# Smaller expert blocks with the weights as the moving operand, and attention values one tile at a time

## What was changed

SB goes from 256 to 128 and the 47 blocks become 79 places of 128 rows. In gate and up the transposed rows are now stationary and the weights move, 512 columns at a time, so h comes out with rows on the partitions and is transposed by TensorE (four matmuls against the identity, evicted by ScalarE) before the down product. The order on TensorE is gate, transposes of the last h, up, transposes of the next rows, down of the place before. Each place has three weight gathers (gate, up, down) in place of one, each with its own semaphore, and the row buffers are four deep. In attention the values of tile i-1 are taken in every step i, and the batches of other matmuls move to other steps. The tables of the router follow the new sizes.

```diff
-SB = 256
-NB = 47
-NT = SB // 128
-NS = NB * NT
+SB = 128
+NB = 79
+NS = NB
 NJ = T // SB + (T % SB > 0)
...
-    l0_wx = dt("l0_wx", [NE * 128, 12288], BF16, kind="ExternalInput").ap()
+    l0_wx = [dt(f"l0_w{c}", [NE * 128, 4096], BF16, kind="ExternalInput").ap() for c in "gud"]
...
                 if n == 4:
-                    batch = {0: (0, 4), 2: (4, 8)}
+                    batch = {1: (0, 4), 3: (4, 8)}
                 elif n == 8:
-                    batch = {0: (0, 4), 2: (4, 8), 4: (9, 13), 6: (13, 17)}
+                    batch = {1: (0, 4), 3: (4, 8), 5: (9, 13), 7: (13, 17)}
                 elif n == 12:
-                    batch = {0: (0, 4), 4: (4, 8), 6: (9, 13), 10: (13, 17)}
+                    batch = {1: (0, 4), 4: (4, 8), 7: (9, 13), 10: (13, 17)}
                 elif self.L:
-                    batch = {0: (0, 4), 4: (4, 8), 8: (9, 13), 12: (13, 17)}
+                    batch = {1: (0, 4), 5: (4, 8), 9: (9, 13), 13: (13, 17)}
                 else:
-                    batch = {0: (0, 4), 4: (4, 8), 10: (8, 13), 14: (13, 17)}
+                    batch = {1: (0, 4), 4: (4, 8), 9: (8, 13), 13: (13, 17)}
                 return batch.get(kc, (0, 0))
...
-        def g_w(g, b):
+        def g_w(g, b, c, last):
+
 
             wp = (b + 2) % 3
             if b == 0:
@@ -313,10 +314,10 @@
             elif b < 3:
                 g.wait_ge(e_u, 32)
             else:
-                g.wait_ge(m_d1, NT * (b - 2))
+                g.wait_ge((m_g, m_u, m_d1)[c], b - 2)
             off = bass.IndirectOffsetOnAxis(ap=idx[:, i_w + blk(b):i_w + blk(b) + 1], axis=0)
-            g.indirect_dma_start(w_buf[wp], None, l0_wx[:, :], off, bounds_check=NE * 128 - 1,
-                                 oob_is_err=False).then_inc(m_w[wp], 16)
+            g.indirect_dma_start(w_buf[wp][:, c * 4096:(c + 1) * 4096], None, l0_wx[c][:, :], off,
+                                 bounds_check=last, oob_is_err=False).then_inc(m_w[c][wp], 16)
 
         def g_x(g, b):
 
@@ -324,20 +325,18 @@
                 g.wait_ge(r_idx, 1)
                 for i in range(4):
                     g.wait_ge(a_xd[i], 16 * 4)
-            if b >= 2:
-                g.wait_ge(m_tr, NT * (b - 1))
-            for j in range(NT):
-                x0 = o_xt[b % 2] + j * 1024
-                c = i_x + NT * blk(b) + j
-                g.indirect_dma_start(a16t[:, x0:x0 + 1024], None, xn_d[:, :],
-                                     bass.IndirectOffsetOnAxis(ap=idx[:, c:c + 1], axis=0),
-                                     ).then_inc(m_x[b % 2], 16)
+            if b >= 4:
+                g.wait_ge(m_tr, b - 3)
+            c = i_x + blk(b)
+            g.indirect_dma_start(a16t[:, o_xt[b % 4]:o_xt[b % 4] + 1024], None, xn_d[:, :],
+                                 bass.IndirectOffsetOnAxis(ap=idx[:, c:c + 1], axis=0),
+                                 ).then_inc(m_x[b % 4], 16)
...
-                    g_w(g, 0)
-            g_x(g, 0)
-            g_w(g, 1)
-            g_x(g, 1)
-            g_w(g, 2)
-            for b in range(2, NB):
+                    for c in range(3):
+                        g_w(g, 0, c, last)
+            for b in range(3):
                 g_x(g, b)
-                if b + 1 < NB:
-                    g_w(g, b + 1)
+            for b in range(1, NB):
+                g_w(g, b, 0, last)
+                g_w(g, b, 1, last)
+                if b + 2 < NB:
+                    g_x(g, b + 2)
+                if b > 1:
+                    g_w(g, b - 1, 2, last)
+            g_w(g, NB - 1, 2, last)
             g_kv(g, atts[0])
...
-                for j in range(NT):
-                    n = NT * b + j
-                    y0 = (NT * blk(b) + j) * 128
-                    q.wait_ge(m_e0, n + 1)
-                    q.wait_ge(m_e1, n + 1)
-                    q.dma_start(out=y_d[y0:y0 + 128, :], in_=y_sb[j]).then_inc(m_yd[j], 16)
-                if b == 46:
-
-                    q.wait_ge(m_d1, NT * 47)
+                q.wait_ge(m_e0, b + 1)
+                q.wait_ge(m_e1, b + 1)
+                q.dma_start(out=y_d[blk(b) * 128:(blk(b) + 1) * 128, :], in_=y_sb[b % 3]).then_inc(m_yd[b % 3], 16)
+                if b == 76:
+
+                    q.wait_ge(m_d1, 77)
                     q.dma_start(out=a16t[:, 0:8192], in_=l0_sd[:, :]).then_inc(e_ldd, 16)
...
-        def t_tr(t, b, j):
-
-            n = NT * b + j
-            if j == 0:
-                t.wait_ge(m_x[b % 2], 16 * NT * (b // 2 + 1))
-            if n:
-                t.wait_ge(m_tv, n)
-                t.wait_ge(m_ts, n)
-            x0 = o_xt[b % 2] + j * 1024
+        def t_tr(t, b):
+
+            t.wait_ge(m_x[b % 4], 16 * (b // 4 + 1))
+            if b:
+                t.wait_ge(m_tv, b)
+                t.wait_ge(m_ts, b)
+            x0 = o_xt[b % 4]
             for hc in range(NHC):
                 i = t.matmul(pb[4 + hc // 4][:, hc % 4 * 128:hc % 4 * 128 + 128],
                              a16t[:, x0 + hc * 128:x0 + hc * 128 + 128], cst16[:, B_ID:B_ID + 128],
                              start=True, stop=True)
             i.then_inc(m_tr, 1)
 
-        def t_gu(t, b):
-
-            w = w_buf[(b + 2) % 3]
-            t.wait_ge(m_tv, NT * (b + 1))
-            t.wait_ge(m_ts, NT * (b + 1))
-            t.wait_ge(m_w[(b + 2) % 3], 16 * (b // 3 + 1))
+        def t_gate(t, b):
+
+            wp = (b + 2) % 3
+            t.wait_ge(m_tv, b + 1)
+            t.wait_ge(m_ts, b + 1)
+            t.wait_ge(m_w[0][wp], 16 * (b // 3 + 1))
+            if b:
+                t.wait_ge(m_si, b)
+            for hc in range(NHC):
+                x0 = o_xf[b % 2] + hc * 128
+                i = t.matmul(pb[0], a16t[:, x0:x0 + 128], w_buf[wp][:, hc * 512:hc * 512 + 512],
+                             start=(hc == 0), stop=(hc == NHC - 1))
+            i.then_inc(m_g, 1)
+
+        def t_up(t, b):
+            wp = (b + 2) % 3
+            t.wait_ge(m_w[1][wp], 16 * (b // 3 + 1))
+            if b >= 2:
+                t.wait_ge(m_h, b - 1)
+            for hc in range(NHC):
+                x0, w0 = o_xf[b % 2] + hc * 128, 4096 + hc * 512
+                i = t.matmul(pb[2 + b % 2], a16t[:, x0:x0 + 128], w_buf[wp][:, w0:w0 + 512],
+                             start=(hc == 0), stop=(hc == NHC - 1))
+            i.then_inc(m_u, 1)
+
+        def t_ht(t, b):
+
+            t.wait_ge(m_h, b + 1)
+            if b:
+                t.wait_ge(m_ht, b)
             for ic in range(4):
-                n = 4 * b + ic
-                if n >= 2:
-                    t.wait_ge(m_h, n - 1)
-                for hc in range(NHC):
-                    x0 = o_xf[b % 2] + hc * SB
-                    i = t.matmul(pb[n % 2][:, 0:SB], w[:, hc * 512 + ic * 128:hc * 512 + ic * 128 + 128],
-                                 a16t[:, x0:x0 + SB], start=(hc == 0), stop=(hc == NHC - 1))
-                i.then_inc(m_g, 1)
-                for hc in range(NHC):
-                    x0 = o_xf[b % 2] + hc * SB
-                    w0 = 4096 + hc * 512 + ic * 128
-                    i = t.matmul(pb[2 + n % 2][:, 0:SB], w[:, w0:w0 + 128],
-                                 a16t[:, x0:x0 + SB], start=(hc == 0), stop=(hc == NHC - 1))
-                i.then_inc(m_u, 1)
-                if ic < 2 and b:
-                    t_dn(t, b - 1, ic)
-                if ic >= 2 and b + 1 < NB:
-                    t_tr(t, b + 1, ic - 2)
-
-        def t_dn(t, b, j):
-
-            w = w_buf[(b + 2) % 3]
-            n = NT * b + j
-            if j == 0:
-                t.wait_ge(m_h, 4 * (b + 1))
+                h0 = o_h[b % 2] + ic * 128
+                i = t.matmul(pb[1][:, ic * 128:ic * 128 + 128], a16t[:, h0:h0 + 128],
+                             cst16[:, B_ID:B_ID + 128], start=True, stop=True)
+            i.then_inc(m_hp, 1)
+
+        def t_dn(t, b):
+
+            wp = (b + 2) % 3
+            t.wait_ge(m_ht, b + 1)
+            t.wait_ge(m_w[2][wp], 16 * (b // 3 + 1))
             for half in range(2):
-                if n:
-                    t.wait_ge(m_e0 if half == 0 else m_e1, n)
+                if b:
+                    t.wait_ge(m_e0 if half == 0 else m_e1, b)
                 for ic in range(4):
-                    h0 = o_hb[b % 2] + ic * SB + j * 128
-                    w0 = 8192 + ic * 1024 + half * 512
-                    i = t.matmul(pb[6 + half], a16t[:, h0:h0 + 128], w[:, w0:w0 + 512],
+                    h0, w0 = o_ht[b % 2] + ic * 128, 8192 + ic * 1024 + half * 512
+                    i = t.matmul(pb[6 + half], a16t[:, h0:h0 + 128], w_buf[wp][:, w0:w0 + 512],
                                  start=(ic == 0), stop=(ic == 3))
                 i.then_inc(m_d0 if half == 0 else m_d1, 1)
...
-            for j in range(NT):
-                t_tr(t, 0, j)
+            t_tr(t, 0)
             for b in range(NB):
-                t_gu(t, b)
-            for j in range(NT):
-                t_dn(t, NB - 1, j)
-
```

(195 more changed lines are left out.)

## The program it belongs to

```python
xn = layernorm(x)                        # layer 0
s = attention(xn, Wq, Wk, Wv, Wo)        # 16 heads of 64, 4 kv heads, rope, no mask
tidx, tw = route(xn)                     # 4 of 16 experts for each row
# each expert: (silu(x @ g.T) * (x @ u.T)) @ d.T, inner width 512
routed = einsum("te,teh->th", combine(tidx, tw), experts(xn))
x = x + s * silu(routed + shared(xn))    # shared expert: inner width 1024
xn = layernorm(x)                        # layer 1
s = attention(xn, W_qkv, W_out)          # 16 heads of 64, causal
x = x + s * silu(mlp(xn))                # dense MLP, inner width 3072
```

## Baseline

| | |
|---|---|
| median of 3 runs | 2,890.21 us (2,812.95 to 2,966.37) |
| profiled execution, its own time | 2,820.65 us |
| its span, slowest core (7) | 2,818.8 us |
| spans of the 8 cores | 2,725.7 to 2,818.8 us |
| mean granted clock, core 7 | 0.957 |
| TensorE busy | 2,419.6 us (86%) |
| ScalarE busy | 1,152.7 us (41%) |
| VectorE busy | 1,085.8 us (39%) |
| GpSimd busy | 366.5 us (13%) |
| DMA | 246.48 MB, mean 87 GB/s |

### One profiled run, no edit

How to read it: one execution, slowest core, us unless ns; L and a number is a source line. 1 busy time by engine, 2 the same in 40 slices (tenths; PEclk the granted TensorE clock), 3 DMA queues, 4 the chain that set the end, 5 groups by cost and what they waited for, 6 DMA issues and landing times.

```text
span 2818.8 us, 43684 instructions; the slowest of 8 cores (2725.7 to 2818.8 us)
## 1 busy us (share of the span) xinstructions
PE 2419.6 (86%) x15178; PEld 1181.4 (42%) x15178; DVE 1085.8 (39%) x1714; ACT 1152.7 (41%) x1503; POOL 366.5 (13%) x476
## 2 busy tenths in 40 slices
PE   4876788787888698999999982899999989899996
PEld 2334566565666343333333331344444434333332
DVE  4662222222323412445555546111011024785545
ACT  3311222222222014998888853111111100467884
POOL 3322211221221242000000001110011000000000
PEclk9998999999999899999999995999999999999999
DMA  7105534525344343001111114421022012122112
GB/s 216 52 26 187 165 109 165 186 94 156 109 127 157 127 135 116 20 16 46 46 42 46 42 59 136 164 75 45 15 75 75 0 53 71 42 72 65 50 39 75
DMA packets 69904, 246.48 MB, mean 87 GB/s; under 512 B 13952, under 2 KB 13984, under 8 KB 67008
## 3 DMA queue, kind: packets, MB, share of 16 engines
q0 software_dynamic: 36432, 156.12, 17.4%
q1 hardware_dynamic: 33264, 87.57, 9.4%
HBM read 289.51 MB, written 45.61 MB: 119 GB/s over the span
## 4 chain that ended last, share of the span: by engine, by line
PE 75%; DVE 7%; issue 6%; DMA 5%; ACT 4%; DVEq 2%; POOL 1%; another core or an unknown queue 1%; ACTq 0%; SPq 0%; POOLq 0%
PE pst L839 8%; PE pst L641 7%; PE pb L864 6%; PE pb L661 6%; PE pb L743 6%; PE pst L726 6%; PE pst L730 6%; PE pst L635 6%; PE pb L868 5%; PE pb L792 4%; PE pb L812 4%; ACT a16t L1019 3%; PE pb L780 3%; PE pst L764 2%; PE pst L569 2%
## 5 line engine op out<-in xcount | busy, mean ns | idle before, releaser
L1019 ACT ACTIVATE a16t<-pst 128x1024 bf16<-128x1024 f32 (+1 forms) x832 | 775.2, 975 | 172.5 <-PE pst L841 104.7
L839 PE MATMUL pst<-a16t 64*128 64x512 bf16 (+1 forms) x832 | 307.8, 372 | 36.9 <-ACT a16t L1019 33.2
L864 PE MATMUL pb<-a16t 128*64 128x512 bf16 (+1 forms) x832 | 314.2, 380 | 0.4 <-DVE a16t L1346 0.4
L865 PE MATMUL pb<-a16t 128*64 128x512 bf16 (+1 forms) x832 | 314.3, 380 | 0.0
L841 PE MATMUL pst<-a16t 64*128 64x512 bf16 (+1 forms) x832 | 310.8, 376 | 0.0
L868 PE MATMUL pb<-a16t 128*64 128x512 bf16 (+1 forms) x832 | 302.5, 368 | 0.4 <-DVE a32t L1347 0.4
L869 PE MATMUL pb<-a16t 128*64 128x512 bf16 (+1 forms) x832 | 302.6, 368 | 0.0
L839 PEld LDWEIGHTS pst<-a16t 64*128 64x128 bf16 x832 | 76.4, 93 | 336.1 <-issue 331.9
L1353 DVE RECIPROCAL a32t<-a32t 128x512 f32<-128x512 f32 x64 | 214.6, 3353 | 6.2 <-issue 0.4
L1245 DVE TENSOR_TENSOR a16t<-a32t,pst 128x256 bf16<-128x256 f32 x188 | 79.2, 421 | 352.4 <-PE pst L641 311.8
L1275 DVE TENSOR_TENSOR a16t<-a32t,pst 128x512 bf16<-128x512 f32 x96 | 66.0, 687 | 360.5 <-PE pst L730 348.1
(11 more groups left out here) (163 smaller groups left out, 3643.4 us busy)
## 6 DMA issues: line engine op xcount, KB each, us to landing
y_d<-g_sb SPq DMA_DIRECT2D x94, 256.0 KB
a32t<-x_in SPq DMA_DIRECT2D x32, 512.0 KB, 4.1
a16t<-l_wq POOLq DMA_DIRECT2D x64, 256.0 KB, 3.0
a32t<-x_res SPq DMA_DIRECT2D x32, 512.0 KB, 4.0
a16t<-l_g POOLq DMA_DIRECT2D x48, 256.0 KB, 2.9
a16t<-l_u POOLq DMA_DIRECT2D x48, 256.0 KB, 3.1
x_res<-a32t SPq DMA_DIRECT2D x16, 512.0 KB, 5.0
out<-a32t SPq DMA_DIRECT2D x16, 512.0 KB, 4.9
```

Source lines behind the costliest of these rows:

```text
L839: t.matmul(ps[:, f:512], a16t[0:64, k0:k0 + 128], a16t[0:64, q0 + f:q0 + TC], start=True, stop=not diag)
L864: t.matmul(pb4[0:64, f:TC], a16t[:, v0:v0 + 64], pa, start=st, stop=sp)
L865: t.matmul(pb4[64:128, f:TC], a16t[:, v0 + 64:v0 + 128], pc, start=st, stop=sp)
L1019: s.activation(a16t[:, pt:pt + 2 * TC].rearrange("p (h w) -> p h w", w=TC)[:, :, f:TC], pst[i % 2][:, 0:1024].rearrange("p (h w) -> p h w" ...
```

## Timing with the edit

Faster: a run takes 4.5% less time than it did.

| | before | after |
|---|---|---|
| median of 10 runs each | 2,839.18 us | 2,762.06 us |
| profiled execution, its own time | 2,820.65 us | 2,684.90 us |
| its span, slowest core (7) | 2,818.8 us | 2,683.4 us |
| spans of the 8 cores | 2,725.7 to 2,818.8 us | 2,599.2 to 2,683.4 us |
| GpSimd busy, core 7 | 366.5 us | 540.4 us |

The ratio is 0.9548, with a 95% interval of 0.9504 to 0.9593: 4.5% faster. The medians of all runs lie nearer together, since in some executions the cores of one die take longer; the ratio leaves those out.

The account below looks back on a forecast made before the run. TensorE was taken to set the time in layer 0's routed experts and both attentions. Gains of 131 less 30 and 15 gave 86 us off the profiled 2,821, so 2,735; as a measured median 2,755 us, range 2,670 to 2,840.

Parts of the forecast that it names:

- the wait at the start of a block: Layer 0 experts: about 1.5 us per block of TensorE waiting for two evictions of transposes, which the change removes.
- the price of the transposes: Expert block start: the 2.1 us left after the 1.5 us wait, booked to 16 transposes at 0.13 us each.
- What a place costs: Expert stage: 47 blocks at about 14.9 us are 700 us; 79 places are 569 with surplus, 131 us less.
- 6.8 us before any surplus: One new expert place: 24 matmuls of 512 columns at 5.2 us plus 12 transposes at 1.6 us.
- 6% over its counted blocks: Expert stage: its own surplus of 6%, carried to the places, raises 79 of them from 537 to 569 us.
- The 30 us of waits for weights: Expert weight prefetch: 3 MB expert changes have under 20 us of lead instead of about 28, costing 30 us.
- The attention: Both attentions: more changes between scores and values lose 15 us together; layer 1, PE 99.4% busy, pays each directly.
- four gathers in every place would become the pace: Experts, GpSimd: four 1 us gathers exceed 6.8 us; at 9.5 us a place, kernel about 2,890 us; chance of slower 0.07.

## Looking back

### Why the direction was right and the gain too small

The kernel became faster because the routed experts shrank from 706.0 to 547.0 us on the slowest core. The main cause is that fewer padded rows are worked, 79 places of 128 rows in place of 94 half blocks. The kernel before with 7 of its 47 blocks left out (14 half blocks) had an expert stage 114.7 us shorter on core 7 and 100.2 shorter on core 0. The second cause, nearly as large, is that TensorE no longer stands still between blocks. The kernel before with all its 47 blocks, its transposes moved one step earlier and its row gathers issued two blocks further ahead took 549.2 us for the stage on core 0, where before took 634.0: 85 less. That run was on another chip; core by core there, its spans were 77 us shorter than those of before on core 7 and 122 on core 3, which stood on the longer die.

These two are 163 us together on core 0, a core whose matmul results do not come late. Line 635, the gate matmuls, and line 618, the transposes, in the profile of before, core 0:

```profile
L635 PE MATMUL pst<-a16t,g_sb x512: 269/273/418, 234.6 to 846.5; 128*128 128x256 bf16 x171
its engine sat idle before it (us, times) until:
  issue: 76.7, 47
  DVE a16t L1224: 69.8, 47
```

```profile
L618 PE MATMUL pb<-cst,a16t x752: 216/219/314, 230.4 to 847.9; 128*128 128x128 bf16 x188
its engine sat idle before it (us, times) until:
  issue: 22.1, 11
  DMA a16t<-xn_d,idx: 18.2, 7
```

Line 635 on core 7:

```profile
L635 PE MATMUL pst<-a16t,g_sb x512: 269/273/421, 229.4 to 913.3; 128*128 128x256 bf16 x171
its engine sat idle before it (us, times) until:
  issue: 128.7, 47
  DVE a16t L1224: 121.7, 47
```

So core 0 spent 69.8 us before the gate matmuls in waits for VectorE's eviction of the transposes and 18.2 before the transposes in waits for rows, 88 us of 634.0, and 634.0 less 88 is 546, near the 549.2 that were measured with the waits taken away. From 549.2 to the 471.2 of the change are 78 us more. Fewer half blocks account for 88 of them (15 at 5.84 us each, 549.2 divided by 94), and a place of the change, with four more transposes in it, costs 0.12 us more than a half block (471.2 divided by 79 is 5.96), which gives 10 back. That last price is what is left over and was not tried by itself.

On core 7 the change has both gains too, but late matmul results, here called lateness, cost it about as much after (76 us) as before (about 72, by the stages of cores 7 and 0).

Point by point:

- That the wait at the start of a block is real idle time, and that it goes, was right. Its size, 1.5 us of a block on core 7, was too small. The gate group that starts at 576.30 us has 2.57 us of idle time in its own row, and over the stage core 7 waited 121.7 us in 47 blocks, 2.6 us each. Against the 548.5 us that the same blocks take without waits and lateness, core 7 lost 158 us of 706.0, 3.4 us a block. The step that failed was to count only part of this gap as waiting and to book the rest as the price of the transposes (0.13 us each). Where nothing disturbs them, twelve transposes and 24 matmuls of 512 columns take 5.85 us, and with 0.216 for each matmul (eight of the gate start 1.73 us before what follows) that leaves 0.055 us for a transpose.
- What a place costs is where the stage's gain was missed. Fifteen half blocks fewer at 7.51 us, what one cost on core 7, are 113 us, as forecast (112). The other 46 us are 79 places that cost 0.59 us less each than a half block did, and the forecast had 19 us for this.
- The place was forecast at 6.8 us before any surplus: the median on core 7 was 6.68 and the mean 6.88, so the number fitted, but by luck, as dear transposes in the forecast stood for lateness in the run. On core 0 it was 5.85. The extra is lateness in the up product and the transposes. Without the weight gathers after the third place core 7's stage fell from 547.0 to 471.2 us, so on this chip the gathers are needed for it. Their number alone does not explain it: before had 141 gathers and was late on core 7, the kernel with the transposes moved and rows ahead had 141 as well and was not (up product at VectorE after 1.22 to 1.33 us in the mean over its eight cores, 1.63 on core 7 of before), and the change with one weight gather for each place had 158 and was not either. Nor does it go with gathers of rows that follow right behind gathers of weights: in before and in the change with one gather the rows start 1.3 us behind the weights alike, and only the first was late. The kernel with only its transposes moved was still late on core 7, 1.55 us in the mean and 1.27 on its core 0. All kernels that were late ran on one chip and the two that were not on another. There cores 0 to 3 were the longer ones before, by 75 us, but no trace of before was taken there, so the chip is not ruled out, and the cause stays open.
- The forecast took the stage of before to run 6% over its counted blocks and carried this over to the new places. It did not appear: 79 places at 6.9 us are the 547 us. A part of it before was TensorE's clock. Over the stage the granted clock was 0.95 before and 0.99 after on core 7, a mean over its two levels, 1.2 and 2.4 GHz, and it was 0.99 for the old blocks too once their waits were gone. With waits for weights put in (one gather for a place), it fell to 0.91 on core 0.
- The 30 us of waits for weights did not come. The trace of after shows none before the gate matmuls. The split into three gathers, of which gate's and up's need not wait for the down product, keeps them away. With one gather for a place, issued after the down product three places before, the gate matmuls of core 0 waited 99.1 us for weights and the kernel took 0.979 of the time of before in place of 0.955.
- The attention was forecast to lose 15 us in both layers together from more changes between scores and values. The sign was right and so was the reason for layer 1, the size too small: 20 us, all in layer 1. Layer 0 did not move with the order (567.7 us before, 569.7 after, 570.2 with the old order put back). Layer 1 took 380.7 us before, 400.5 after and 381.0 with the old order put back, and TensorE was busy 382.5 us in place of 360.8 with as many matmuls. The 19.8 us over 320 tiles are 62 ns for each. Scores are matmuls of 64 rows by 128 columns and values 128 by 64. The Trainium skill (TensorEngine Tiling (Array Packing), "Key Properties") says that a change of tiling mode drains the engine, and the trace agrees in direction: the changes doubled and the matmuls stayed the same. The steps of the other matmuls moved with the order, and the two were not tried apart. In layer 0 there was slack. Windows over 560 us of its attention, before, after, and with the old order put back:

```profile
1100.00:1660.00 560.00, 533.84 (x3472) 181.91 (x3474) 275.72 (x291) 491.92 (x505) 15.04 (x28) 0.99 0.12 35
```

```profile
950.00:1510.00 560.00, 557.55 (x3480) 161.72 (x3478) 275.25 (x290) 475.06 (x505) 15.05 (x28) 1.00 0.11 35
```

```profile
930.00:1490.00 560.00, 532.76 (x3469) 181.44 (x3469) 275.18 (x290) 489.35 (x503) 15.04 (x28) 1.00 0.12 35
```

TensorE's busy time rose from 533.8 to 557.6 us with as many matmuls and fell to 532.8 with the old order, so the changes cost TensorE as much as in layer 1, but out of idle time, and the stage stayed within 2 us.

The sum by terms: the stage gained 159 and not 131, the loads cost 0 and not 30, attention cost 22 and not 15 (20 by the order, 2 in layer 0 from something else), the start of the stage came 2.5 us later. 28 + 30 - 7 - 2 is the 49 us between the forecast 86 and the measured 135. That four gathers in every place would become the pace was named as the strongest way to a slower kernel, and it did not come: GpSimd was busy 304.5 of 547 us. The weight gathers did cost 76 us on core 7, but by lateness.

The median of 2,762.06 us lies 7 us from the forecast 2,755, but that nearness is luck: the median of ten lies 77 us above the profiled execution, where the forecast had put 20 on top. By the profiled executions the forecast was 2,735 and the time 2,685.

### What to carry to other kernels

Before a loop's tiling is changed, count what TensorE needs for one round on the core that is disturbed least; what lies above it is waits, and here a new order with deeper buffers alone gave 85 us where the whole change gave 163. When a wait is taken away, look at what was hidden behind it: moving the transposes alone gave core 0 14.5 us of 85, as gathered rows came late. In attention, where TensorE has no slack, taking scores and values in turns for each tile costs more than taking two of each.

### What the runs showed of the hardware

Matmul groups can end late with nothing in the trace between their starts: on core 7 the up product reached VectorE 2.91 us after its first matmul in the median and on core 0 2.07, with the same instructions, and only the four cores of one die had it. It cost core 7 76 us in the change (547.0 us for the stage, 471.2 with the weight gathers after the third place left out). In the kernel before it was about 72 us, an estimate by the stages of core 7 (706.0) and core 0 (634.0).

A gather whose indices are all out of bounds still holds GpSimd as long as one that brings rows. Of the 237 weight gathers of the change on core 7 only 52 brought weights (128 packets of 8 KB each), and all of them took 984 to 1,153 ns; with the gathers of rows, one for each of the 79 places, GpSimd was busy 304.5 us of the 547.
